# Coarse embedding of an LM tower: two tiles of exponentials per transpose, block-diagonal weights in the product

## The diff under test

Two tiles' exponentials (2 x 64 = 128 columns) are transposed at once, so that the rows of the result are the clusters of the one tile above those of the other. The coarse weights become a block-diagonal table of 128 rows and 2 x 65 columns, and one product of 130 columns yields both tiles. Four transposes a chunk become two, four products (eight matmul instructions, as 32-bit products take two each) become two (four instructions), and ScalarE copies 128 x 256 instead of 64 x 512. All 16 chunks use the new helpers. VectorE clears the table ahead of its load, the coarse weights are loaded twice, and the load queue waits for the clearing.

```diff
-        c["coarse_w"] = keep("coarse_w_sb", [CLUSTERS, HALF + 1])
+        c["coarse_w"] = keep("coarse_w_sb", [P, 2, HALF + 1])
...
-        "clusters": [(c["cluster_b"][:, :], rows(cluster_b)), (c["coarse_w"][:, 0:HALF], coarse_w)],
+        "clusters": [(c["cluster_b"][:, :], rows(cluster_b)), (c["coarse_w"][0:CLUSTERS, 0, 0:HALF], coarse_w),
+                     (c["coarse_w"][CLUSTERS:2 * CLUSTERS, 1, 0:HALF], coarse_w)],
...
-    expo_t = early_ring("expo_t", 2, [CLUSTERS, CHUNK])
+    expo_t = early_ring("expo_t", 2, [P, 2 * P])
...
             for name in ("biased", "clusters", "gains", "late"):
+                if name == "clusters":
+                    sp.wait_ge(sums_column, 1)
...
-                    for t in range(TILES):
-                        last = nc.tensor.transpose(psE[0:CLUSTERS, t * P:(t + 1) * P], expo[u % 2][:, t, :], c["ident"][:, :])
+                    for i in range(2):
+                        last = nc.tensor.transpose(psE[:, i * P:(i + 1) * P],
+                                                   expo[u % 2][:, 2 * i:2 * i + 2, :].rearrange("p t n -> p (t n)"), c["ident"][:, :])
...
-                    for t in range(TILES):
-                        last = nc.tensor.matmul(coarse_sums(u)[:, t, :], expo_t[u % 2][:, t * P:(t + 1) * P],
-                                                c["coarse_w"][:, :], start=True, stop=True)
+                    for i in range(2):
+                        last = nc.tensor.matmul(row_bank(u)[:, 2 * i * (HALF + 1):2 * (i + 1) * (HALF + 1)],
+                                                expo_t[u % 2][:, i * P:(i + 1) * P],
+                                                c["coarse_w"][:, :, :].rearrange("p b n -> p (b n)"), start=True, stop=True)
...
-                    nc.scalar.activation(expo_t[u % 2][:, :], psE[0:CLUSTERS, :], ACT.Copy).then_inc(exp_t_copied, 1)
+                    nc.scalar.activation(expo_t[u % 2][:, :], psE[:, 0:2 * P], ACT.Copy).then_inc(exp_t_copied, 1)
...
-            nc.vector.memset(c["coarse_w"][:, HALF:HALF + 1], 1.0).then_inc(sums_column, 1)
+            nc.vector.memset(c["coarse_w"][:, :, :], 0.0).then_inc(sums_column, 1)
+            dve.wait_ge(sums_column, 1)
+            for i in range(2):
+                nc.vector.memset(c["coarse_w"][i * CLUSTERS:(i + 1) * CLUSTERS, i, HALF:HALF + 1], 1.0).then_inc(sums_column, 1)
```

More of the change, by code:

```diff
@@ L1059, in _ @@
             pe.wait_ge(made, 4)
-            pe.wait_ge(sums_column, 1)
+            pe.wait_ge(sums_column, 3)
             pe.wait_ge(loaded["clusters"], 16 * len(loads["clusters"]))
```

## The computation

```python
fine_emb = fine_embed_w[location_ids]                                # 64 features
cluster_logits = loc_to_cluster_w.T[location_ids] + loc_to_cluster_b # 64 clusters
cluster_dist = softmax(cluster_logits)
coarse_emb = einsum('bsc,ch->bsh', cluster_dist, coarse_embed_w)     # 64 features
h = concatenate([fine_emb, coarse_emb])
h = h + attention(layernorm(h))
h = h + mixture(layernorm(h))
```

## Where the time went without the edit

| What | Before |
|---|---|
| Median of 3 runs | 1064.07 us |
| The profiled execution: its own time | 1062.62 us |
| The profiled execution: span | 1060.6 us |
| TensorE matmuls busy, whole span | 1001.9 us (94%) |
| VectorE busy, whole span | 917.0 us (86%) |
| ScalarE busy, whole span | 794.2 us (75%) |
| From 100 to 640 us: TensorE, VectorE, ScalarE busy | 534.99, 495.97, 445.67 us |
| From 100 to 640 us: granted TensorE clock | 1.00 |
| Chain that ended last: TensorE, VectorE, issue, ScalarE | 75%, 9%, 6%, 3% |

### Its profile

How to read it: one execution, slowest core, us unless ns; L and a number is a source line. 1 busy time by engine, 2 the same in 40 slices (tenths; PEclk the granted TensorE clock), 3 DMA queues, 4 the chain that set the end, 5 groups by cost and what they waited for, 6 DMA issues and landing times.

```text
span 1060.6 us, 29854 instructions
## 1 busy us (share of the span) xinstructions
PE 1001.9 (94%) x12048; PEld 476.7 (45%) x12048; DVE 917.0 (86%) x2344; ACT 794.2 (75%) x1521; POOL 235.7 (22%) x365
## 2 busy tenths in 40 slices
PE   2868999999999999999999999999999988999998
PEld 1622444434343434434443434434444433778776
DVE  3879999998989899999989898987999965998874
ACT  5631888787887878887888878786888768767763
POOL 5731122223232314232232222120000001111100
PEclk9965999999999999999999999998999989999999
DMA  3265424342626162516161616161450401363101
GB/s 84 90 190 89 70 48 101 65 97 48 114 62 103 46 123 75 85 60 114 54 102 46 113 46 92 45 131 32 66 80 31 131 13 51 110 194 91 40 21 40
DMA packets 80549, 84.71 MB, mean 80 GB/s; under 512 B 22228, under 2 KB 58137, under 8 KB 80409
## 3 DMA queue, kind: packets, MB, share of 16 engines
q1 hardware_dynamic: 78364, 78.62, 33.7%
q0 software_dynamic: 2048, 4.20, 1.7%
HBM read 48.13 MB, written 34.60 MB: 78 GB/s over the span
## 4 chain that ended last, share of the span: by engine, by line
PE 75%; DVE 9%; issue 6%; ACT 3%; POOL 3%; DMA 2%; SPq 1%; DVEq 0%; POOLq 0%; ACTq 0%
PE psM L905 18%; PE psS L927 18%; PE psO L942 17%; PE psS L1025 5%; DVE b_neg_max L1490 5%; PE psS L1038 3%; PE psO L1038 2%; ACT prob L1206 2%; PE psE L858 2%; DMA max_rows<-mpart_t 1%; PE psE L887 1%; PE psE L827 1%; PE psE L124 1%; PE psM L981 1%; PE psE L874 1%
## 5 line engine op out<-in xcount | busy, mean ns | idle before, releaser
L1490 DVE TENSOR_REDUCE b_neg_max<-psM 128x1 f32<-128x512 f32 x1024 | 646.0, 682 | 58.8 <-PE psM L905 48.1
L1206 ACT ACTIVATE prob<-psS 128x512 f32<-128x512 f32 x1024 | 548.1, 601 | 160.0 <-PE psS L927 156.0
L905 PE MATMUL psM<-ks,qs 96*32 96x512 bf16 x4096 | 416.9, 395 | 13.5 <-DMA ks<-qk_parts 7.1
L927 PE MATMUL psS<-qs,ks 99*32 99x512 bf16 x4096 | 403.9, 385 | 13.1 <-DMA qs<-max_rows 6.9
L942 PE MATMUL psO<-prob,vs 128*17 128x512 f32 x2048 | 267.3, 596 | 1.4 <-ACT prob L1206 1.0
L905 PEld LDWEIGHTS psM<-ks,qs 96*32 96x32 bf16 x4096 | 111.9, 97 | 219.4 <-DVE b_neg_max L1490 125.7
L927 PEld LDWEIGHTS psS<-qs,ks 99*32 99x32 bf16 x4096 | 111.8, 97 | 197.2 <-ACT prob L1206 82.7
L1281 ACT ACTIVATE prob<-psS,b_sb 128x512 f32<-128x512 f32 x64 | 43.9, 687 | 44.7 <-PE psS L1025 44.7
L942 PEld LDWEIGHTS psO<-prob,vs 128*17 128x17 f32 x2048 | 55.1, 97 | 47.7 <-ACT prob L1206 8.8
L556 POOL CAST mpart<-b_both_max 128x16 bf16<-128x16 f32 x32 | 6.3, 196 | 278.5 <-DVE b_both_max L1496 278.5
L505 POOL DMA_INDIRECT a_emb<-in_table,idx_all x64 | 62.8, 982 | 18.6 <-issue 16.7
(11 more groups left out here) (169 smaller groups left out, 941.8 us busy)
## 6 DMA issues: line engine op xcount, KB each, us to landing
qk_parts<-a_qk_part SPq DMA_DIRECT2D x48, 256.0 KB, 2.7
qs<-qk_parts SPq DMA_DIRECT2D x192, 64.0 KB, 3.9
ks<-qk_parts SPq DMA_DIRECT2D x90, 128.0 KB, 4.5
o_cols<-ot SPq DMA_DIRECT2D x32, 256.0 KB, 2.1
v_rows<-a_vrow SPq DMA_DIRECT2D x16, 272.0 KB, 2.3
vs<-v_rows SPq DMA_DIRECT2D x8, 544.0 KB, 6.7
h_rows<-a_emb SPq DMA_DIRECT2D x16, 256.0 KB, 2.1
o_in<-o_cols SPq DMA_DIRECT2D x16, 256.0 KB
```

What stands on the lines that cost most here:

```text
L905: last = nc.tensor.matmul(psM[max_bank[n]][q * HP:(q + 1) * HP, :], qs[buf][0:DATA_ROWS, half, hh, at + q * HP:at + (q + 1) * HP], ks[buf] ...
L927: last = nc.tensor.matmul(psS[unit % SRING][q * HP:(q + 1) * HP, :], ks[buf][0:ROWS, GH * gb + head, tile * P + q * HP:tile * P + (q + 1) ...
L1206: nc.scalar.activation(prob[step % PRING][:, head, :], psS[unit % SRING][:, :], ACT.Exp).then_inc(score_free, 1)
L1490: nc.vector.tensor_reduce(neg_max[e % 2][:, half_keys, unit:unit + 1], psM[max_bank[n]][:, :], AX.X, ALU.max, negate=True).then_inc(max_fr ...
```

## Forecast, written ahead of the run

The prediction took TensorE to bound the late chunks: twelve savings of 0.7 us make 8.4, three quarters counted as 6 us, plus 2 us for the first four chunks, in all 8 us less: 1056 us, between 1051 and 1062.

## On the chip

New time over old: 0.989, so faster.

The changed kernel took 1052.45 us, the median of four runs (1051.55 to 1052.77), against 1063.91 us before, where a fourth run has joined the first three: 11.5 us less, a ratio of 0.989 with a 95% interval of 0.9875 to 0.9906.

What follows compares the result with a forecast made beforehand.

Steps and rivals of the forecast that it cites:

- That TensorE sets the pace there: Where the late chunks run, TensorE is busy for 535 of 540 us at full clock, VectorE for 496, ScalarE for 446.
- three quarters of each saving: Twelve late chunks save 8.4 us; as VectorE and ScalarE also pace parts of the loop, 6 us were counted.
- The strongest way to the other side: VectorE takes TensorE's place and absorbs the late saving; the longer load queue delays the first chunk by 1 us: 1064.5 us.
- The size of the saving in a chunk: Each late chunk saves 0.7 us on TensorE, from products and transposes together; twelve save 8.4 us.
- The term of the product: In a late chunk, four product instructions instead of eight save about 0.48 us.
- The distance from one instruction to the next: Late products of 65 columns start 0.117 us apart; those of 130 columns should come about every 0.11 to 0.12 us.
- The transposes: In a late chunk, two wide transposes take some 0.41 us instead of 0.63 for four narrow ones, saving 0.22 us.
- That the price goes by instruction: Late products of 130 columns should start about as far apart as those of 65, so halving the instructions saves time.
- The first four chunks: In their chain of dependent steps, product, transposes and copy get shorter; 2 us counted for the four.
- the clearing and the second load of the table: Ahead of the loop, both fit ahead of VectorE's bias work and cost nothing.

## Afterwards

### Why the prediction was right, and where its sum was off

**The main cause.** The gain is 11.5 us (1063.91 to 1052.45, ratio 0.989). Its largest part, 7.0 us, is TensorE's time in the twelve late chunks: with only these chunks changed, the stretch that holds them took 582.9 us against 590.1, and the kernel 9.95 us less in all. Each late chunk saves 0.57 to 0.60 us, 0.39 at the products (1.13 to 0.74 us) and 0.18 to 0.20 at the transposes (0.66 to 0.48 us). Of the rest, about 3.3 us come from a shorter wait in a stretch that the change doesn't touch, which the prediction did not have, and 1 to 4 us from the first four chunks.

**That TensorE sets the pace there** was right: it was read from 535 busy us in 540. The prediction let only three quarters of each saving arrive, since VectorE and ScalarE pace parts of the loop. In fact all twelve savings arrived in full: 7.0 us at the 23rd copy. The strongest way to the other side, that VectorE would absorb the late saving, did not happen; its 1064.5 us also leaves out the 2 us of the first chunks, as 1064.07 - 2 + 1 gives 1063.1.

**The size of the saving in a chunk** was put at 0.70 us and is 0.58. The term of the product was 0.48 and measured 0.39. The distance from one instruction to the next was right: by the single start times in the traces the products follow each other 0.112 us apart with 65 columns and with 130. Only the first distance of a group is longer, 0.215 us with 130 columns and 0.161 with 65. So the saving is 4 x 0.112 - 0.054 = 0.39 us; the prediction took one even distance of 0.117 us from busy time and used it for both shapes. The transposes were put at 0.22 and measured 0.18 to 0.20. The two errors, a saving too large and an arrival too small, left 6 us forecast against 7.0; that they partly cancel is luck.

**That the price goes by instruction** was right, and was tested: with the wide transposes but a product for each tile again, on 128 rows and 65 columns, the eight instructions cost 1.13 us, as they had on 64 rows. The weight loads go with this: in the trace the eight of a narrow product together take 0.96 us and the four of a wide one 0.52, each lasts 0.19, so they start (0.96 - 0.19) / 7 = 0.11 and (0.52 - 0.19) / 3 = 0.11 us apart. The Trainium skill, in "TensorE: Matmul & The Clock Gate", section "LDWEIGHTS (loading the stationary operand)", says that a weight load's time depends on its columns and not on its rows, P / 1.2 ns for P columns, by which an estimate for the 128 here is 107 ns. The trace agrees as far as distances go, with 0.11 us from start to start at 64 and at 128 rows; the record of one load lasts 0.19 us.

**The first four chunks** were put at 2 us. In the first of them the product was to be halved, by nearly 1 us, with 0.5 us of transposes and 0.2 us of copy beside it; measured are 0.73 (1.98 to 1.25 us), 0.38 (1.05 to 0.67) and 0.21 (0.60 to 0.39). That the clearing and the second load of the table cost nothing was right: with them alone the time was 1.0013 of before (0.9993 to 1.0033). The two profiles of before and after differ by 1.3 us at the first product with the values, but that number is worth little: in five traces of kernels with all matmuls narrow and the old queue order that product came at 105.1 to 110.3 us (median 108.2), in three with wide first chunks throughout at 103.8, 104.2 and 104.8. By those it is about 4 us. How much of it is the place where TensorE's granted clock falls wasn't separated.

**What the prediction left out** is a stretch that the change doesn't touch. Near 710 us the small store of the maxima stands in the load queue behind three stores of 256 KB, the last late chunk's parts, and the score products wait for it. Before, the store took 3.9 to 4.2 us to reach the next load, TensorE waited 2.6 to 3.0 us, and the granted clock fell to 0.86 to 0.93 of full from 708 to 732 us in four of five traces. With wide matmuls in any of the chunks it took 2.2 to 2.4 us, TensorE waited 1.1 to 1.7 us, and the clock stayed full from 708 to 732 us in all five traces. The stretch from the 23rd to the 29th copy of the output, from about 695 us on, is 131.3 us against 128.0 in the medians of five traces each, 3.3 us. The wait alone is about 1.4 us of that, as the one narrow trace in which the clock did not fall has 129.4 us, and the fallen clock the rest. That the wait is worth microseconds of the whole was shown in the kernel before: with the maxima's store issued ahead of the parts and nothing else changed, the wait was gone, the stretch took 126.5 us and the kernel 3.7 us less (1060.5 against 1064.2). It also is why the two halves of the change, 6.4 us with only the first four chunks changed and 9.95 with only the late ones, add up to 4.9 us more than the whole: each brings these 3.3 us. The other 1.6 us are no more than what two measurements of the whole change differ by (11.5 us, and 13.0 with no-operations ahead of it). The forecast was 8 us less, and the 3.3 us are nearly all of what was gained beyond it.

**Why the store is quicker** is told by its packets. In the five traces with all matmuls narrow, 8 of its 128 packets start only when an instruction load of 16 KB and 0.93 to 0.97 us has ended, and the stores' last packet ends 1.3 to 1.7 us later than in the five with wide matmuls, where none is held up. The table, its clearing and its second load without the wide matmuls changed nothing (ratio 1.0013), nor did one more load (1.0003).

**What is open** is why the loads fall so. It goes with fewer instructions on TensorE in ten traces out of ten, but in one of the wide kernels the load comes at the same place as before and is only just too late to hold anything up. No-operations ahead of TensorE's program, 64 before and 192 after, did not move the loads, so no run changed their place alone, and it is not shown that another saving of instructions would bring the same. Nor do the parts add up exactly: 4.0 + 7.0 + 3.3 = 14.3 us by the profiles, while the medians of the timed runs differ by 11.5 to 13.0 us; the first stage's part is the uncertain one.

### What to carry to other kernels

Where TensorE is busy without a gap, small 32-bit products cost by instruction: two tiles of 64 rows laid one above the other and a block-diagonal table give half as many at only a little more each, zeros included. Price such a change by the distances between starts of the nearest shapes, the first of a group apart from the others, and where the engine is truly full, count the saving in full. Before a difference in the first stage or at a lone transfer wait is put down to the change, look at a second profile of the same kernel; and look for small, urgent transfers that are issued behind large ones, as putting them first was worth 3.7 us here.

### What the runs showed of the hardware

A small store can be held up by a load of TensorE's instructions. Over the eight traces with the old queue order and without no-operations, with the three places that wait for larger stores left out (near 325, 710 and 840 us), the way from the maxima's store to the next load had a median of 1.47 us (1.44 to 2.55) in 184 cases with no instruction load from 0.5 us ahead of the issue to 1.5 us behind it, and of 3.24 us (1.48 to 3.64) in the 22 with one at 0.5 to 1.5 us behind it. In all eleven traces there are 27 such cases, and in 26 of them exactly 8 of the store's 128 packets start only when the load has ended. Near 710 us it is the same in the five traces with a store to load of 3.9 to 4.2 us. This is read from traces; no experiment moved a load.

The same program's first stage ended 5.1 us apart in two executions, with the granted clock of TensorE at 1.00 in the one and 0.67 in the other from 36 to 42 us. And near 720 us four waits of TensorE of 2.9 to 3.0 us were followed by the lower clock, at which four products took 0.43 us instead of 0.22, while one of 2.6 us and five of 1.1 to 1.7 us were not.

In all twelve late chunks the 32-bit products start 0.112 us apart, with 65 columns on 64 and on 128 rows and with 130 columns on 128, but for the first distance of a group (0.161 us with 65 columns, 0.215 with 130).
